# GpSimd's scatters of sets 1 and 2 woven between its weight halvings, and the gathers of group 0 held to the units' pace

### Which function is being tuned?

```python
logits = h2 @ router_w
probs = jax.nn.softmax(logits, axis=-1)
topw, topi = jax.lax.top_k(probs, TOP_K)          # 2 of 8 experts for every token
topw = jax.nn.softmax(topw, axis=-1)
combine = jnp.sum(jax.nn.one_hot(topi, N_EXPERTS) * topw[..., None], axis=1)
shared = swiglu(h2, sh_gate, sh_up, sh_down)
eout = jnp.einsum('etf,efd->etd', jax.nn.silu(gate) * up, e_down)
spec = jnp.einsum('etd,te->td', eout, combine)
X = X + shared + spec
```

### What does the change do?

In GpSimd's table the 16 scatters of set 1, two at the front and 14 after them in one run, become pairs with one halving step between two pairs; the eight scatters of set 2 alternate one by one with halving steps. The scatters of set 2 wait for 24 to 31 finished units, one more for each, and the eight gathers of group 0 for 33 to 40. The instructions and the amounts of data stay the same.

```diff
+PACED_SCATTER = 24
+PACE_FROM, PACE = 33, 1
 POOL_ORDER = {
     0: "scatter:0 x8 high_weights:0 scale:3 low_weights:0 "
-       "high_weights:1 scatter:1 scatter:1 scatter:1 scatter:1 scatter:1 scatter:1 scatter:1 scatter:1 scatter:1 scatter:1 scatter:1 "
-       "scatter:1 scatter:1 scatter:1 scatter:1 scatter:1 low_weights:1 high_weights:2 low_weights:2 high_weights:3 low_weights:3 "
-       "high_weights:4 scatter:2 scatter:2 scatter:2 low_weights:4 high_weights:5 scatter:2 scatter:2 scatter:2 low_weights:5 "
-       "high_weights:6 scatter:2 low_weights:6 high_weights:7 scatter:2 low_weights:7 high_weights:8 low_weights:8 gather:0 gather:0 "
-       "gather:0 gather:0 gather:0 gather:0 gather:0 gather:0 root_before:0 ..."
+       "high_weights:1 scatter:1 scatter:1 low_weights:1 scatter:1 scatter:1 high_weights:2 scatter:1 scatter:1 low_weights:2 "
+       "scatter:1 scatter:1 high_weights:3 scatter:1 scatter:1 low_weights:3 scatter:1 scatter:1 high_weights:4 scatter:1 "
+       "scatter:1 low_weights:4 scatter:1 scatter:1 high_weights:5 scatter:2 low_weights:5 scatter:2 high_weights:6 scatter:2 "
+       "low_weights:6 scatter:2 high_weights:7 scatter:2 low_weights:7 scatter:2 high_weights:8 scatter:2 low_weights:8 "
+       "scatter:2 gather:0 gather:0 gather:0 gather:0 gather:0 gather:0 gather:0 gather:0 root_before:0 ..."
@@ def scatter(s):
+                if s == 2:
+                    pool.wait_ge(u_sem["mul"], PACED_SCATTER + TOP * i + k)
                 pool.indirect_dma_start(out=XS[s][:], ...).then_inc(xs_in[s], 16)
@@ def gather(g):
+                if g == 0:
+                    pool.wait_ge(u_sem["mul"], PACE_FROM + PACE * (TOP * i + k))
                 pool.indirect_dma_start(out=GY[:, gy_of(b), k, :], ...).then_inc(gy_in[g % 2], 16)
```

### What does the profiler show before the change?

One profiled execution on the slowest core, in us unless ns is written; L12 is line 12 of the kernel. 1 busy time (PEld: TensorE's weight loads), 2 busy tenths in 40 slices (PEclk: granted clock), 3 DMA queues, 4 the chain that ended last, 5 costly groups with the idle time before them and its releaser, 6 DMA issues.

```text
span 474.4 us, 10837 instructions
## 1 busy us (share of the span) xinstructions
PE 408.5 (86%) x3660; PEld 318.3 (67%) x3660; DVE 307.1 (65%) x881; ACT 259.6 (55%) x556; POOL 284.4 (60%) x538
## 2 busy tenths in 40 slices
PE   4868879999999967946997997789896999999996
PEld 3746556766677746735875786678684877887774
DVE  3655966888988844726632444276678695969664
ACT  1223455777777833514564587248667458374552
POOL 7795788777975355376287030737287644384552
PEclk9997987999999995976999899979999798999999
DMA  8900054000040003010533211102200000000000
GB/s 213 350 12 0 1 169 128 3 3 3 2 167 6 3 34 96 17 51 22 148 105 112 72 40 39 48 18 61 62 24 11 1 0 3 22 2 23 0 23 23
DMA packets 27229, 25.11 MB, mean 53 GB/s; under 512 B 2779, under 2 KB 24283, under 8 KB 26843
## 3 DMA queue, kind: packets, MB, share of 16 engines
q1 hardware_dynamic: 24840, 20.09, 13.6%
q0 software_dynamic: 2048, 4.20, 2.8%
q10 hardware_dynamic: 288, 0.14, 0.1%
HBM read 14.32 MB, written 10.09 MB: 51 GB/s over the span
## 4 chain that ended last, share of the span: by engine, by line
PE 60%; POOL 11%; DVE 9%; another core or an unknown queue 8%; issue 5%; ACT 3%; DMA 2%; POOLq 0%; SPq 0%; DVEq 0%; ACTq 0%
PE PS L2219 7%; PE PS L1960 4%; PE PS L2045 4%; PE PS L2206 4%; PE PS L2047 4%; PE PS L2046 4%; PE PS L1949 3%; PE PS L2099 3%; PE PS L2097 3%; PE PS L2098 3%; PE PS L1954 3%; PE PS L1994 3%; PE PS L1922 3%; PE PS L1937 2%
## 5 line engine op out<-in xcount | busy, mean ns | idle before, releaser
L931 POOL TENSOR_TENSOR HLO<-work,HHI 128x512 fp32r<-128x512 f32 x39 | 50.1, 1290 | 41.0 <-ACT HHI L1156 41.0
L1514 DVE TENSOR_TENSOR work<-PS,work 128x256 f32<-128x256 f32 x69 | 29.2, 423 | 47.3 <-ACT work L1112 33.6
L1112 ACT ACTIVATE work<-PS 128x256 f32<-128x256 f32 x69 | 26.4, 385 | 51.0 <-PE PS L2099 33.2
L2219 PE MATMUL PS<-W0D,work 128*128 (+1 forms) x276 | 46.3, 294 | 7.1 <-ACT work L1118 4.9
L876 POOL DMA_INDIRECT RAW<-YS,POS x32 | 30.7, 960 | 29.3 <-DMA YS<-YB 21.1
L1381 DVE TENSOR_REDUCE nmax<-PS 128x4 f32<-128x512 f32 x64 | 42.2, 683 | 9.4 <-PE PS L1922 9.2
L2219 PEld LDWEIGHTS PS<-W0D,work 128*128 128x128 f32 x276 | 39.6, 207 | 9.0 <-issue 8.1
L2206 PE MATMUL PS<-identf,work 128*128 128x128 f32 x138 | 28.9, 294 | 17.6 <-ACT work L1118 16.2
L988 ACT ACTIVATE EX<-PS 128x512 f32<-128x512 f32 x64 | 35.1, 604 | 13.1 <-PE PS L1937 12.9
L1163 ACT ACTIVATE work<-PS 128x512 f32<-128x512 f32 x40 | 23.9, 597 | 32.1 <-PE PS L2047 31.7
L2206 PEld LDWEIGHTS PS<-identf,work 128*128 128x128 f32 x138 | 18.8, 152 | 26.9 <-issue 17.8
(11 more groups left out here) (374 smaller groups left out, 1211.9 us busy)
## 6 DMA issues: line engine op xcount, KB each, us to landing
XB<-XS SPq DMA_DIRECT2D x11, 256.0 KB
YS<-YB SPq DMA_DIRECT2D x11, 256.0 KB
RAW<-in_first_gate_up_dram SPq DMA_DIRECT2D x1, 2304.0 KB, 12.5
XS<-XB SPq DMA_DIRECT2D x2, 960.0 KB, 5.4
W0D<-in_first_down_dram SPq DMA_DIRECT2D x1, 1152.0 KB, 14.8
X<-in_x_dram SPq DMA_DIRECT2D x4, 256.0 KB, 6.1
XS<-XB SPq DMA_DIRECT2D x1, 1024.0 KB, 6.9
out_dram<-X SPq DMA_DIRECT2D x3, 256.0 KB, 2.0
```

Source lines behind the costliest of these rows:

```text
L931: pool.tensor_tensor(HLO[k % LAG][:], HH[k % 2][:], HHI[k % LAG][:].bitcast(F32), ALU.subtract).then_inc(m_sem["lo"], 1)
L1514: dve.tensor_tensor(HMU[u % 3], PS[:, UNIT_BANKS[u % 3], F0:2 * F0], SGU[u % 2], ALU.mult).then_inc(u_sem["mul"], 1)
L2219: ins = pe.matmul(y, HTU[u % 2][:, c * P:(c + 1) * P], weights_of(u, W0D, 2 * D, c * D, D), start=(c == 0), stop=(c == 1))
```

### How fast was the old version?

| what | value |
|---|---|
| measured time, median of 3 runs | 437.56 us (435.92 to 439.22) |
| span of the profiled execution | 474.4 us |
| TensorE (PE) busy in the profiled execution | 408.5 us, 86% |
| GpSimd (POOL) busy | 284.4 us, 60% |
| VectorE (DVE) busy | 307.1 us, 65% |
| ScalarE (ACT) busy | 259.6 us, 55% |
| 16 scatters of XS<-XG (sets 0 and 2), and 8 + 8 of HG and E3T (set 1) | 15.9 us for the first 16, median 962 to 966 ns each |
| 32 gathers RAW<-YS | 30.7 us, 960 ns each |

### What happened to the run time?

Change in run time: +1.4%.

With the change the kernel took 443.09 us (median of 4 runs, 439.33 to 445.25) against 437.3 us before (4 runs, 435.92 to 439.22): a ratio of 1.0142, 95% interval 1.0087 to 1.0196. It became slower by about 6 us.

A forecast was written before the change was run, and what follows sets the result against it. The units were taken to bound the time, paced by TensorE at about 1.37 us a unit. To the 437.3 us before, 5 us of the 6.2 us later load were added: 442.5 us, range 431 to 446.

The forecast's parts named there:

- The stall in the profile is not in the measured runs: TensorE's units during set 1's 16 scatters: the 16.3 us of unexplained idle time in the profile is doubted in measured runs.
- The profiler seems to make it: Whole chain: 38 us of unexplained time, with the profiled execution 36.8 us above the measured median, seems made by the profiler.
- Scatters and units are level, with no slack: First quad of set 1: load done at 222.3 us, turn at about 218.6 or 222 us, so no slack.
- The halvings add 6.2 us: GpSimd, set 1: seven halving steps between the scatters make the load 6.2 us later.
- All but 1 us of it comes out as loss, the rest may be slack: TensorE waiting for set 1's load: 5 us of the 6.2 us counted as loss, a little may be slack.
- The paced scatters of set 2 and gathers of group 0 are free: GpSimd, set 2 and group 0: they come at nearly the same units as before, no cost and no gain.
- Nothing behind gives it back: After set 1's load: later stores, gathers and chunks follow the units, so none of the delay is recovered.
- The rival: Set 1 on GpSimd: mixing halvings and scatters costs; with halvings in one block, 438 to 440 us. No chance given.

### Why was the prediction right, and which of its steps were not?

The main cause of the loss of about 6 us: seven halving steps (GpSimd's splitting of weights) woven between the 16 scatters of set 1 (GpSimd's transfers of rows to DRAM) make the last scatter start 25.7 us after the first instead of 20.1. The load of the set's first quad (up to four blocks of 128 rows, which TensorE turns before it computes with them) needs all 16, and TensorE, which takes its work in the program's order, stood idle for 5.7 us waiting for that load where it had waited 1.0 us before. With this part of the change, the weaving, alone the kernel took 441.9 us (ratio 1.0119, interval 1.0052 to 1.0186); with all the rest of the change but without this part it took 435.8 us (1.0009, 0.9974 to 1.0044), so the cause is shown from both sides. The time of 442.5 us and its direction held (443.09 measured), the closeness of the number in part by luck, as the steps show:

- **"The stall in the profile is not in the measured runs": held, and the whole forecast hung on it.** The first profile had 38 us of idle time without a cause, much of it beside bursts of scatters, and invited the reading that breaking up bursts would win it back. A second profile of the unchanged kernel, with the same bursts, had none of it in its chain of waits.
- **"The profiler seems to make it": not borne out.** The profiled execution of the second profile took 439.21 us at a span of 437.4, that with the change 441.74 at 439.9, and the three others lie at spans of 435.3 to 440.5 us: five profiled executions without such idle time in their chains. It belonged to that one execution. A pair of rows shows that it was not the bursts that went: the change leaves the eight scatters of set 0 as they were, and there too ScalarE stood still in the first profile and not after the change. ScalarE's timeline in the first profile, and then after:

```profile
179.08 0.69 ACT L1106 ACTIVATE HHI<-PS,columns 128x512 fp32r<-128x512 f32 x1 [9.16 <-remote]
```

```profile
172.13 0.69 ACT L1112 ACTIVATE HHI<-PS,columns 128x512 fp32r<-128x512 f32 x1 [2.61 <-PE PS L2085]
```

  It is the same instruction: 9.16 us of unexplained idle time in one execution, 2.61 us of waiting for TensorE in the other.
- **"Scatters and units are level, with no slack": held, with the load too large.** The load was put at 4.3 us or more, the shortest of the disturbed profile; it takes 2.7 us (chain of the second profile). So the quad was there 25.1 us after the first scatter (184.53 to 209.65 us) and not 26. TensorE wanted it 24.1 us after the first scatter (208.63 us, the 1.02 us of waiting being left out), inside the 22 to 26 us that the estimate came to. There was no slack at all: it already waited 1.0 us.
- **"The halvings add 6.2 us": a little too much.** The stretch from the first to the last start of a scatter grew by 5.6 us. Part of a halving falls into the 0.30 us that otherwise lies between two scatters: one of 1.30 us widens that gap to 1.49 us.
- **"All but 1 us of it comes out as loss, the rest may be slack": about right in size, but not for that reason.** The wait grew by 4.5 us (1.02 to 5.56) with the weaving alone, and 4.7 us (to 5.73) in the whole change. What is missing to the 5.6 us is not slack: TensorE itself reached the quad 1.0 and 1.3 us later after the first scatter (25.1 and 25.4 us against 24.1), as its units were held up on the way. Most of that is one place, where a halving on GpSimd ran beside an update of X on VectorE. Rows of GpSimd, VectorE and TensorE with the weaving alone, and then of VectorE and TensorE in the unchanged kernel:

```profile
186.06 1.29 POOL L841 TENSOR_TENSOR W1L_gate<-RAW,W1H_gate 128x512 fp32r<-128x512 f32 x1
186.25 1.66 DVE L1644 SCALAR_TENSOR_TENSOR X<-Z,tg,X 128x512 f32<-128x512 f32 x1
189.05 0.68 PE L2212 MATMUL PS<-W0D,work 128*128 128x128 f32 x4 [0.98 <-DVE X L1582]
```

```profile
187.11 0.74 DVE L1651 SCALAR_TENSOR_TENSOR X<-Z,tg,X 128x512 f32<-128x512 f32 x1
188.99 0.68 PE L2219 MATMUL PS<-W0D,work 128*128 128x128 f32 x4 [0.32 <-DVE X L1589]
```

  The update takes 1.66 us instead of 0.74 (1.67 in the whole change). That the halving is the reason is read from the overlap; no run takes it away alone. In all, the first turn of set 1 came 5.6 and 6.0 us later after the first scatter than in the unchanged kernel.

  A term was left out too. Behind the wait TensorE worked at the lower of its two clocks, 1.2 GHz: the pieces of a unit in the chain after the wait take 0.43 us where they took 0.23. From the first turn of set 1 to the next it is 8.8 us after the change (217.35 to 226.13), 7.4 us with the weaving alone, and 6.25 us in the unchanged kernel. So 1.2 to 2.5 us come from the clock. Up to the second turn that makes 6.8 us of delay with the weaving alone and 8.5 us in the whole change, of which some came back (last step below). The loss with the weaving alone is 5.2 us by its ratio (2.3 to 8.1 by the interval) and 6.4 us by the medians; that the 5 us of the forecast lie so near is luck in part: the halvings were counted 0.6 us too high, the slack was not there, the clock was left out, and some of the delay came back. The clock by stretches (columns: stretch, its length, busy time of PE, PEld, DVE, ACT and POOL, granted clock, DMA share, GB/s) after:

```profile
211.00:217.00 6.00, 0.63 (x3) 0.19 (x1) 1.93 (x8) 0.94 (x2) 3.73 (x5) 0.97 0.29 91
217.00:224.00 7.00, 6.65 (x29) 5.88 (x29) 1.18 (x2) 2.13 (x6) 1.60 (x2) 0.54 0.65 185
224.00:232.00 8.00, 8.00 (x55) 6.77 (x53) 3.30 (x7) 5.33 (x14) 6.16 (x6) 1.00 0.32 100
```

  A clock of 0.54 stands right behind the 6 us in which TensorE was busy for 0.63; from 224 us on it is 1.00. The Trainium skill, "TensorE: Matmul & The Clock Gate", section "What's actually happening", says that an idle TensorE falls to 1.2 GHz; this row agrees.
- **"The paced scatters of set 2 and gathers of group 0 are free": held.** The kernel with them and without the weaving took 435.8 us, as fast as before. GpSimd does wait for the pace, 6.6 us ahead of the second scatter of set 2, but nobody waits for those scatters then. GpSimd's timeline after:

```profile
222.16 0.99 POOL L863 DMA_INDIRECT XS<-XG,POS  x1 [6.61 <-DVE work L1520]
```

- **"Nothing behind gives it back": held but for the clock, which differs from execution to execution.** From the second turn of set 1 to the first gather of group 1 it is 51.6 us in the unchanged kernel, 51.2 with the weaving alone and 49.5 after the change. All three have a wait of TensorE of 3.0 us in that stretch; behind it the granted clock between 265 and 270 us was 0.50 in the unchanged kernel, and after the change, where that wait ended at 272.6 us, it was 1.00 from 270 to 280 us. So a single pair of profiles does not give the loss: the unchanged kernel's execution had a clock of 0.80 between 325 and 350 us too, where the change had 1.00, and the two spans differ by only 2.5 us. The medians and intervals of the runs give it.

The rival was that mixing halvings with scatters is what costs. With the seven halvings in one block between the first and the last eight scatters, without any alternation, TensorE waited 6.7 us and the kernel took 441.8 us (ratio 1.0146, interval 1.0057 to 1.0234): the wait and the loss are there without mixing. On GpSimd neither slows the other either: woven, a scatter takes mostly 0.96 to 0.98 us and a large subtraction 1.29 to 1.30 us, in one run 0.95 to 0.96 and 1.27 to 1.31 us. The update of X shows that a halving can hold up VectorE; in this kernel TensorE only reached the load later by it and waited less there.

What the unexplained idle time in the first profile came from stays open; none of the five later profiles of this case shows it.

### What carries over to other kernels?

Work that is put between the transfers of a set delays the last of them, and a consumer that needs them all sees the whole sum; so before such work is moved, look for who waits for the last one, and how much slack there is. Idle time without a cause in a profile whose span is far above the measured time should first be looked for in a second profile of the same kernel, before a change is built to remove it. TensorE may pay for a longer wait again by its clock: 1.2 to 2.5 us here, behind waits of 5.6 and 5.7 us. And before side work is moved, look at what the other engines do beside it.

### What did the runs show of the hardware that was not expected?

Five executions under the profiler had spans of 435.3 to 440.5 us, 1.8 to 1.9 us below their times, while one had a span of 474.4 us with 38 us of idle time on several engines for which no instruction, semaphore or transfer of its trace accounts.

A VectorE update of X took 1.66 us instead of 0.74 where GpSimd ran a subtraction of 1.29 us beside it, and 1.67 us in the whole change; that one causes the other is read from the overlap.

Behind the same wait of 3.0 us TensorE's granted clock fell to 0.50 in one execution and stayed at 1.00 in another.

A scatter's GpSimd row ends before its data are there: the last scatter of set 1 takes 0.98 us on GpSimd, but 2.24 us pass from its start to the load that waits for it. The Trainium skill, "Perfetto Trace Analysis", section "DMA Instruction — SWDGE (GPSIMD)", says that the profiler ends such a row when the descriptors are made and not when the data have moved; the two numbers agree.
